# Another order of the first two instances, a place of its own for one difference, and codebook work a step later

**Trace summary.** One profiled execution on the slowest core, in us unless ns is written; L12 is line 12 of the kernel. 1 busy time (PEld: TensorE's weight loads), 2 busy tenths in 40 slices (PEclk: granted clock), 3 DMA queues, 4 the chain that ended last, 5 costly groups with the idle time before them and its releaser, 6 DMA issues.

```text
span 1471.6 us, 37072 instructions
## 1 busy us (share of the span) xinstructions
PE 1460.8 (99%) x15683; PEld 1263.5 (86%) x15683; DVE 1091.5 (74%) x1507; ACT 727.9 (49%) x1330; POOL 752.6 (51%) x532
## 2 busy tenths in 40 slices
PE   8999999999999999999999999999999999999999
PEld 8778888888888888888999999999888888888887
DVE  7788778687786877874488889888676677667663
ACT  6766776766766667666333333343443222222221
POOL 6567777777777777776344444463443112112100
PEclk9999999999999999999999999999999999999999
DMA  3111011101111011111434334346474244244230
GB/s 150 58 45 37 30 45 44 44 32 36 44 45 44 30 37 45 45 44 37 155 126 143 130 129 138 134 160 216 159 235 130 77 143 130 73 132 143 73 116 30
DMA packets 106646, 134.75 MB, mean 92 GB/s; under 512 B 6128, under 2 KB 89328, under 8 KB 105968
## 3 DMA queue, kind: packets, MB, share of 16 engines
q1 hardware_dynamic: 105904, 132.23, 27.1%
q10 hardware_dynamic: 576, 0.16, 0.0%
HBM read 86.23 MB, written 46.14 MB: 90 GB/s over the span
## 4 chain that ended last, share of the span: by engine, by line
PE 96%; DVE 1%; issue 1%; POOL 1%; ACT 1%; DVEq 0%; ACTq 0%; POOLq 0%
PE bank L650 40%; PE bank L893 24%; PE bank L661 22%; PE bank L849 4%; PE bank L769 3%; PE bank L921 1%; PE bank L614 1%; POOL xs_lo L1422 1%; PE bank L939 1%; PE bank L593 0%; PE bank L950 0%; PE bank L907 0%; PE bank L638 0%; DVE thr L1555 0%; DVE thr L1554 0%
## 5 line engine op out<-in xcount | busy, mean ns | idle before, releaser
L650 PE MATMUL bank<-xs_hi,wa 128*128 128x512 f32 x1792 | 564.2, 392 | 2.6 <-DVE wa L1526 1.6
L1432 POOL TENSOR_TENSOR accr<-accr,sqst 128x512 f32<-128x512 f32 x248 | 351.2, 1426 | 155.6 <-ACT sqst L1123 112.9
L650 PEld LDWEIGHTS bank<-xs_hi,wa 128*128 128x128 f32 x1792 | 336.3, 188 | 76.4 <-issue 2.3
L650 PE MATMUL bank<-xs_lo,wa 128*128 128x512 f32 x896 | 348.8, 389 | 0.0
L661 PE MATMUL bank<-wv,xs_hi 128*128 128x256 f32 x1792 | 323.6, 283 | 0.1
L893 PE MATMUL bank<-ot,wo_main 128*128 128x512 f32 x1344 | 316.6, 392 | 0.0
L893 PEld LDWEIGHTS bank<-ot,wo_main 128*128 128x128 f32 x1344 | 249.5, 188 | 52.6
L661 PEld LDWEIGHTS bank<-wv,xs_hi 128*128 128x128 f32 x1792 | 279.7, 192 | 2.0 <-issue 1.6
L661 PE MATMUL bank<-wv,xs_lo 128*128 128x256 f32 x896 | 253.6, 283 | 0.0
L1526 DVE TENSOR_TENSOR wa<-wraw,wa 128x256 fp32r<-128x256 f32 (+1 forms) x160 | 158.9, 993 | 97.7 <-ACT wa L1039 96.0
L1244 ACT ACTIVATE ot<-bank,vec 128x256 fp32r<-128x256 f32 x256 | 100.3, 476 | 239.0 <-PE bank L893 146.1
(11 more groups left out here) (221 smaller groups left out, 1733.1 us busy)
## 6 DMA issues: line engine op xcount, KB each, us to landing
values_b<-v_spill SPq DMA_DIRECT2D x62, 512.0 KB, 4.7
wraw<-in_wqk SPq DMA_DIRECT2D x32, 512.0 KB, 3.5
v_spill<-vo SPq DMA_DIRECT2D x64, 256.0 KB, 2.3
v_spill<-sqst SPq DMA_DIRECT2D x64, 256.0 KB, 2.4
score_spill<-sqst SPq DMA_DIRECT2D x32, 256.0 KB, 2.0
wraw<-in_wv SPq DMA_DIRECT2D x16, 512.0 KB, 5.0
wraw<-score_spill SPq DMA_DIRECT2D x16, 512.0 KB, 4.0
accr<-in_wo SPq DMA_DIRECT2D x16, 512.0 KB, 5.6
```

What stands on the lines that cost most here:

```text
L650: ins = pe.matmul(dst[:, :], wa[:, col:col + P], xpart[:, j - 1, kt, n * CH:(n + 1) * CH], start=(first and k == 0), stop=(k == 5), skip_g ...
L1432: pool.tensor_tensor(a, a, sq_slot(count), ALU.add).then_inc(acc_done, 1)
```

**Timings so far.**

| | before |
|---|---|
| median of 3 runs | 1476.97 us (1475.43 to 1477.54) |
| the profiled execution | 1473.42 us |
| its span in the profile | 1471.6 us |
| TensorE busy | 1460.8 us (99%) |
| VectorE busy | 1091.5 us (74%) |
| ScalarE busy | 727.9 us (49%) |
| GpSimd busy | 752.6 us (51%) |

**Computes.**

```
h = einsum('bct,bcd->bdt', x, cond_weights[condition])     # "mixing"
q = h @ Wq + bq ; k = h @ Wk + bk ; v = h @ Wv + bv         # 512 -> 4096
q, k = rms_norm(q, gq), rms_norm(k, gk)
x = x + softmax(q k^T / sqrt(128)) v @ Wo + bo              # per head
delta = lora_B @ lora_A * scale                             # "lora"
cb = codebook / max|codebook|
thresholds = (cb[:-1] + cb[1:]) * 0.5
idx = searchsorted(thresholds, (weight + delta) / scale_g)  # 63 levels
w_eff = (cb[idx] ...) * scale_g + delta
x = x + experts(x @ w_eff.T)
```

**Patch.** On TensorE, instance 0 runs `p6` ahead of `p5` and puts `p1` and `p2` of instance 1 ahead of its own `p3`, and instance 1 runs `p6` ahead of `p5` as all later ones do. The parts of ScalarE, VectorE and GpSimd in the first two instances are put in another order. Difference 4 of group 2 gets columns of `qk` of its own in place of `sqst`, and so waits for no earlier reader. The sort of the thresholds and the first value move from instances 4 and 5 to 5 and 6; the levels that instances 5 and 6 held go to 27 and 45. The two lora matrices are loaded ahead of the weights and have semaphores of their own, so that the lora product doesn't wait for the weights. What is computed stays the same.

```diff
--- before.py
+++ after.py
@@ -71,7 +71,7 @@
 
 
 def levels_qk(s):
-    return 0 if s < 5 or s > 58 else 2 if s > 6 and s % 6 == 1 else 1
+    return 0 if s < 7 or s > 58 else 2 if s % 6 == 1 or s in (27, 45) else 1
 
 
 def levels_v(s):
@@ -165,6 +165,7 @@
         b12 = (sqst[:, 0, :], snap[:, 2, :], sqst[:, 0, :], qk[:, 3584:4096])
         tt = ({j: sqst[:, j, :] for j in (1, 2, 3, 4)},
               {j: qreg[:, 1536 + j * 512:2048 + j * 512] for j in (1, 2, 3, 4)})
+        tt_of = [tt[0], tt[1], {**tt[0], 4: qk[:, 2560:3072]}, tt[1]]
 
 
         blk = {(name, par): qk[:, (2 * i + par) * 512:(2 * i + par + 1) * 512]
@@ -265,7 +266,7 @@
                  (1, "t2"), (1, "t3"), (1, "t4"), (1, "l3"), (2, "l1"), (2, "l2"), (2, "t1"), (2, "t2"), (2, "t3"), (2, "l3"),
                  (2, "t4"), (3, "l1"), (3, "l2"), (3, "t1"), (3, "t2"), (3, "t3"), (3, "l3"), (3, "t4"))
         T_LO = ((0, 5), (1, 5), (0, 6), (1, 6), (0, 7), (1, 7), (0, 4), (1, 4),
-                (2, 5), (2, 6), (3, 5), (3, 6), (2, 7), (3, 7), (2, 4), (3, 4))
+                (2, 5), (2, 6), (2, 7), (2, 4), (3, 5), (3, 6), (3, 7), (3, 4))
 
         def x_act_at(g, r):
             return X_ACT.index((g, r)) + 1
@@ -281,6 +282,7 @@
         ld_vec = sem("ld_vec")
         ld_code = sem("ld_code")
         ld_quant = [sem("ld_quant0"), sem("ld_quant1")]
+        ld_lora = [sem("ld_lora0"), sem("ld_lora1")]
         ld_awr = sem("ld_awr")
         ld_ffn = sem("ld_ffn")
         ld_raw = sem("ld_raw")
@@ -424,9 +426,9 @@
             load_raw(1)
             sp.wait_ge(mixed, 4 * KI)
             sp.wait_ge(t_lo, 16)
+            sp.dma_start(la[0][0:RANK], lora_a).then_inc(ld_lora[0], 16)
+            sp.dma_start(lbt[0][0:RANK], lora_bt).then_inc(ld_lora[0], 16)
             sp.dma_start(qv[0], w2[:, 0:1024]).then_inc(ld_quant[0], 16)
-            sp.dma_start(la[0][0:RANK], lora_a).then_inc(ld_quant[0], 16)
-            sp.dma_start(lbt[0][0:RANK], lora_bt).then_inc(ld_quant[0], 16)
 
             def load_v_raw(g, half):
                 if g == 0 and half == 0:
@@ -515,9 +517,9 @@
                 store_v(s, 22, c22_done)
                 if u == 1:
                     sp.wait_ge(stat_done, 1)
+                    sp.dma_start(la[1][0:RANK], lora_a).then_inc(ld_lora[1], 16)
+                    sp.dma_start(lbt[1][0:RANK], lora_bt).then_inc(ld_lora[1], 16)
                     sp.dma_start(qv[1], w2[:, 1024:2048]).then_inc(ld_quant[1], 16)
-                    sp.dma_start(la[1][0:RANK], lora_a).then_inc(ld_quant[1], 16)
-                    sp.dma_start(lbt[1][0:RANK], lora_bt).then_inc(ld_quant[1], 16)
                 if s + 1 < N_ST:
                     store_v(s + 1, 11, c11_done)
                 else:
@@ -790,28 +792,24 @@
             mix_group(2)
             for s in range(N_QK):
                 if s == 0:
+                    p6(s)
                     p5(s)
-                    p6(s)
                     p7(s)
                     mix_group(3)
                     p4(s)
-                    p3(s)
                     p1(s + 1)
                     p2(s + 1)
+                    p3(s)
                     continue
-                if s == 1:
-                    p5(s)
-                    p6(s)
-                else:
-                    p6(s)
-                    p5(s)
+                p6(s)
+                p5(s)
                 p1(s + 1)
                 p7(s)
                 if s % 2 == 0:
                     scores(s // 2 - 1)
                 p2(s + 1)
                 if s in (3, 4):
-                    pe.wait_ge(ld_quant[0], 48)
+                    pe.wait_ge(ld_lora[0], 32)
                     pe.wait_ge(lora_zero, 1)
                     pe.wait_ge(kept, s - 2)
                     lora(s - 3)
@@ -862,7 +860,7 @@
                 if s == N_QK + 1:
                     norm_sums()
                 if s == N_QK + 2:
-                    pe.wait_ge(ld_quant[1], 48)
+                    pe.wait_ge(ld_lora[1], 32)
                     pe.wait_ge(lora_zero, 2)
                     pe.wait_ge(var_ready, 2)
                     lora(2)
@@ -1083,7 +1081,7 @@
                 kt, cols = g % 2, slice(g // 2 * CH, (g // 2 + 1) * CH)
                 j = {5: 1, 6: 2, 7: 3, 4: 4}[slot]
                 act.wait_ge(x_dve, x_dve_at(g, f"t{j}"))
-                act.activation(xs_hi[:, slot - 1, kt, cols], tt[g % 2][j], ACT.Copy).then_inc(t_hi, 1)
+                act.activation(xs_hi[:, slot - 1, kt, cols], tt_of[g][j], ACT.Copy).then_inc(t_hi, 1)
 
             def keep_a1(s):
                 act.wait_ge(p_done[1], s + 1)
@@ -1151,19 +1149,21 @@
             difference(1, 6)
             split_qk(7, 0)
             difference(0, 7)
+            split_qk(4, 0)
             difference(1, 7)
             x_block(2, 0)
             x_block(2, 3)
             x_block(2, 1)
             x_block(2, 2)
-            split_qk(4, 0)
             difference(0, 4)
+            keep_a2(0)
             difference(1, 4)
-            keep_a2(0)
+            difference(2, 5)
+            difference(2, 6)
             split_qk(3, 0)
-            difference(2, 5)
             keep_a3(0)
-            difference(2, 6)
+            difference(2, 7)
+            difference(2, 4)
             x_block(3, 0)
             x_block(3, 3)
             x_block(3, 1)
@@ -1187,7 +1187,6 @@
                 if s >= 1:
                     keep_a3(s)
                 else:
-                    difference(2, 7)
                     difference(3, 7)
                 if s % 2 == 1 and h + 1 < H:
                     split_qk(7, h + 1)
@@ -1196,7 +1195,6 @@
                     split_v(6, 0)
                 keep_a1(s + 1)
                 if s == 0:
-                    difference(2, 4)
                     difference(3, 4)
                     split_qk(1, 1)
                 act.wait_ge(c22_done, s + 1)
@@ -1419,7 +1417,7 @@
             def t_low(g, slot):
                 kt, cols = g % 2, slice(g // 2 * CH, (g // 2 + 1) * CH)
                 pool.wait_ge(t_hi, t_at(g, slot))
-                pool.tensor_tensor(xs_lo[:, slot - 1, kt, cols], tt[g % 2][{5: 1, 6: 2, 7: 3, 4: 4}[slot]],
+                pool.tensor_tensor(xs_lo[:, slot - 1, kt, cols], tt_of[g][{5: 1, 6: 2, 7: 3, 4: 4}[slot]],
                                    xs_hi[:, slot - 1, kt, cols].bitcast(F32), ALU.subtract).then_inc(t_lo, 1)
 
             def add_square(count, kind, n):
@@ -1592,8 +1590,8 @@
             def difference(g, j):
 
 
-                t = tt[g % 2]
-                if g >= 2:
+                t = tt_of[g]
+                if g == 3 or (g == 2 and j != 4):
                     dve.wait_ge(t_lo, t_at(g - 2, {1: 5, 2: 6, 3: 7, 4: 4}[j]))
                 if j == 1:
                     dve.wait_ge(x_act, x_act_at(g, 1))
@@ -1702,18 +1700,17 @@
             difference(1, 4)
             x_low(1, 2)
             low_qk(7, 0)
+            low_qk(4, 0)
+            x_low(2, 0)
+            x_low(2, 3)
+            for j in (1, 2, 3):
+                difference(2, j)
+            x_low(2, 2)
+            difference(2, 4)
+            block_11(0)
             dve.wait_ge(ld_vec, 16)
             dve.tensor_tensor(vec[:, :, 3], vec[:, :, 3], vec[:, :, 4], ALU.mult).then_inc(vec_ready, 1)
-            block_11(0)
-            x_low(2, 0)
-            x_low(2, 3)
-            difference(2, 1)
-            low_qk(4, 0)
-            difference(2, 2)
             low_qk(3, 0)
-            difference(2, 3)
-            x_low(2, 2)
-            difference(2, 4)
             block_22(0)
             x_low(3, 0)
             x_low(3, 3)
@@ -1728,13 +1725,13 @@
                     block_12(s - 1)
                 if s == 3:
                     code_steps()
-                if s == 4:
+                if s == 5:
                     code_order(NCODE // 2)
                 if s == 2:
                     dve.wait_ge(t_lo, 16)
                     dve.memset(lora_pad[0], 0.0).then_inc(lora_zero, 1)
                     code_scales(0)
-                if s == 5:
+                if s == 6:
                     first_level(0)
                 if s == 59:
                     straight_through(0)
@@ -1759,6 +1756,8 @@
                 if s + 1 < N_QK:
                     block_11(s + 1)
                 if s in (3, 4):
+                    if s == 3:
+                        dve.wait_ge(ld_quant[0], 16)
                     normalised(s - 3)
                 if s == 2:
                     code_scales(1)
@@ -1856,7 +1855,7 @@
                     variances()
                     dve.memset(lora_pad[1], 0.0).then_inc(lora_zero, 1)
                 if u == 2:
-                    dve.wait_ge(ld_quant[1], 48)
+                    dve.wait_ge(ld_quant[1], 16)
                     normalised(2)
                 if u == 29:
                     invert(0)
```

**Effect.** Run time stayed within half a per cent, down by 0.4%.

| | before | changed |
|---|---|---|
| median of 6 runs | 1477.35 us (1475.43 to 1478.05) | 1470.91 us (1470.25 to 1472.45) |
| span of the profiled execution | 1471.6 us | 1469.1 us |
| TensorE busy | 1460.8 us | 1461.4 us |

The ratio is 0.996, with a 95% interval of 0.9947 to 0.9973: faster by 6.4 us at the medians. The two profiled executions are only 2.5 us apart. Where the other 3.9 us come from is the puzzle of this case.

The account below looks back on a forecast made before the run. TensorE, busy 99% of the span, was taken to bound the kernel. Waits of 0.87 + 1.8 + 1.5 + 1.0 = 5.2 us, less 0.2, gave 5.0 us off: 1472.0 us, 8 in 10 between 1469.8 and 1474.6.

Parts of the forecast that it names:

- TensorE bounds the kernel, and only its waits can pay: Whole kernel: TensorE is busy 99% of the span, so only removing its waits can save time.
- The wait of 0.87 us ahead of product 7: First instance: with product 6 ahead of product 5 the accumulator copy hides under product 5; 0.87 us goes.
- The wait of 1.89 us for the fourth mixing group: Opening: the last difference of group 2 ends about 2.6 us earlier, so 1.8 us of this wait goes.
- stretched operations of GpSimd: GpSimd's remainders: 0.2 us taken off the saving because they stretch.
- The wait of 1.59 us for the next head's weights: Opening: the weight remainder is asked for six matmuls later, its feeders moved forward; 1.5 us goes.
- The wait of 1.7 us of lora's second product: Lora's second product waits for a score copy behind the codebook sort; with the sort a step later this goes.
- 0.7 us comes back at instance 5: The moved sort, 5.7 us, stands ahead of the block sum product 3 of instance 5 needs; 0.7 us back.
- The moved levels land in steps with slack: Levels moved to 27 and 45: expected to fall in steps with slack; no term in the sum.
- the forecast 1.0: Sort and levels: the term of 1.0 us saved in the sum, with 0.7 us expected back.
- The sum, 5.0 us: Whole kernel: 5.2 us of waits removed, less 0.2 for stretched GpSimd remainders, 5.0 us off.
- The strongest way to the other side: GpSimd's eight reordered remainders, the sort and doubled levels hold TensorE for more than is saved: 1478.5 us; slower 0.04.

**Why the prediction was right in its direction and range, and wrong in its sum.**

The main cause of the measured 6.4 us is shorter waits of TensorE in the first two instances, and the half clock that mostly no longer follows one of them. It has two parts. The smaller is the one that was forecast from the trace: at equal full clock the kernel before runs in 1473.4 us and the changed one in 1470.7, 2.7 us less, and the two traces are 2.5 us apart. The larger was not forecast: in 33 of its 45 runs that were recorded with a clock the kernel before had a lower mean clock and took 1476.8 us, 3.4 us more than in the rest, so that its median lay there; the changed kernel had it in 2 of 6, at 1472.35 us. 2.7 and 3.4 are 6.1 of the 6.4.

How those 3.4 us arise was seen in the kernel before with the sort and the levels alone moved, which has the same opening: the wait ahead of the fourth mixing group was 3.07 us instead of 1.89, and after it TensorE was granted half its clock for 3.4 us, so that the group's 32 matmuls took 5.43 us instead of 3.81. So about half of the 3.4 us is clock (1.6) and most of the rest a later start of the group (1.45), for which VectorE's remainders of weights were slower. The changed kernel's own two kinds of runs lie only 1.6 us apart (4 and 2 runs), which is the clock alone. That clock is lost because TensorE had nothing to do was shown by giving it something: with eleven matmuls whose results nobody reads put into the two waits ahead of that group in the kernel before, all 12 runs kept the full clock, against 5 of 23 without them. The median fell from 1476.69 to 1474.71 us, though the interval of the ratio (0.9986 to 1.0003) still includes no change. The Trainium skill says it under "TensorE: Matmul & The Clock Gate", Part 1: "the default state is throttled, and activity releases the throttle." By that sentence, the trace agrees: the level fell after a wait and came back while TensorE computed.

- TensorE bounds the kernel, and only its waits can pay. Right: it is busy 99% before and after, and every step between the traces is at a wait. What the sentence left out is that a wait costs more than its length when the clock falls behind it.
- The wait of 0.87 us ahead of product 7 goes with product 6 ahead of product 5. Right about the wait, no gain by itself: TensorE only came 0.9 us earlier to the next wait. With TensorE's order alone changed the next wait was 2.75 us and the time 1476.29 us against 1476.65.
- The wait of 1.89 us for the fourth mixing group shrinks by 1.8 us, as the last difference of group 2 ends 2.6 us earlier. This step failed. In the changed kernel that difference started at 26.85 instead of 27.08 us and the wait was 2.57 us; the first two waits together gave 0.23 us, not 2.7. The operations taken out of its way were rightly counted, but the three remainders of weights left ahead of it were taken at their short times (0.68, 0.94 and 0.41 us) and took 4.00 us together. The prediction had allowed 0.2 us for stretched operations of GpSimd; it was VectorE's that stretched, by 2 us. With the remainder for weight 4 put behind the difference, it started at 24.19, the wait was 0.20 us and the time 1469.34 us; 1.2 us of that earlier start came ahead of the moved operation, from a run in which the first remainder was short. Held against the frequent kind of run, in which the remainders are slow before as well, the step did better: the difference started at 26.85 instead of 28.53 us and the mixing group at 27.63 instead of 29.31, 1.7 us earlier.
- The wait of 1.59 us for the next head's weights goes. Right: by its place in TensorE's order the changed kernel goes from 0.23 to 2.10 us ahead there.
- The wait of 1.7 us of lora's second product goes, and 0.7 us comes back at instance 5. The first half is right (2.29 to 3.93 us ahead). The second named the wrong place: the sort took 5.1 us in instance 5 (80.88 to 85.99 us) and TensorE didn't wait. What came back, 1.3 us, came between 100 and 600 us, 0.4 to 0.5 us of it at each of the two instances that got a second level. "The moved levels land in steps with slack" was wrong: two new waits of 0.3 us ahead of score products appear in that stretch, behind VectorE's long additions (2.2 us each). With the opening changed and the sort and levels left where they were, nothing came back over the same stretch (1.18 to 1.26 us ahead throughout). So sort and levels together gave 0.3 us of the forecast 1.0 in the trace, and none between the timed runs at full clock (1470.71 without them, 1470.74 with them). Moved alone, with the old opening, they gave the 1.0 us in the trace (1.7 us at the lora product, 0.7 back), with 1475.32 us against 1476.65, a difference that the noise covers.
- The sum, 5.0 us, was twice what the waits gave (2.5 in the trace). It had no term for what parts the median from the profiled execution: 3.4 us, of them 1.6 of lost clock and 1.45 of a later start of the mixing group. The time of 1470.91 us lies in the range by luck, because the two errors stand against each other. The strongest way to the other side, waits on GpSimd's remainders, didn't come: no such wait is in the changed kernel.

The place of its own for the difference wasn't tried apart. In the changed kernel's trace GpSimd had read the old place by 24.28 us and the difference started at 26.85, straight behind the operation before it, so there it bought nothing; in the kernel with the remainder moved the margin is 0.06 us (24.13 and 24.19). The earlier loads of the two lora matrices weren't tried apart either; no wait of TensorE for such a load is in either trace.

**What to carry to other kernels.**

Read the granted clock of every timed run beside its time, and ask whether the profiled execution is of the frequent kind: here the profile of the kernel before was 3.4 us better than its median, and a sum of its waits could not hold what the change did. Where the limiting engine is TensorE, the longest single wait can be worth more than the sum says: here one of 2.5 to 3.1 us was in a part of the runs followed by 3.4 us at half clock (1.6 us more), and waits of 0.9 and 1.2 us with a product between them never were (none of 11 runs). Filling such a wait with matmuls that nobody needs kept the clock in 12 of 12 runs, though nothing got shorter. Taking one wait away moves the next: judge an order by where the last input of the next stage is ready, not by how many operations stand before it.

**What the runs showed of the hardware.**

- Operations of VectorE with both inputs in SBUF lasted 0.68 us or 1.4 to 1.7 us for the same 128x512, while those with one input in a bank stayed at 0.68. Which of the two it is hangs on who started first. GpSimd's timeline, kernel before (VectorE's remainder started at 17.24 and took 0.68):

```profile
16.02 1.31 POOL L1422 TENSOR_TENSOR xs_lo<-qreg,xs_hi 128x512 fp32r<-128x512 f32 x1
17.27 1.79 POOL L1422 TENSOR_TENSOR xs_lo<-sqst,xs_hi 128x512 fp32r<-128x512 f32 x1
```

and the changed kernel (it started at 17.40 and took 1.60, to 19.00):

```profile
17.18 1.27 POOL L1420 TENSOR_TENSOR xs_lo<-sqst,xs_hi 128x512 fp32r<-128x512 f32 x1
18.42 1.73 POOL L1420 TENSOR_TENSOR xs_lo<-qreg,xs_hi 128x512 fp32r<-128x512 f32 x1
```

  Started 0.03 us ahead of GpSimd's, VectorE's ran through and GpSimd's took 1.79 instead of 1.3; started 0.22 us behind, it ended 0.55 us after GpSimd's did. So a quarter of a microsecond between the two starts turned 0.68 into 1.60 us. All eight traces agree: in four VectorE started 0.03 to 0.08 us ahead and took 0.68 us; in four it started 0.12 to 0.39 us behind, took 1.44 to 1.69 us and ended 0.55 to 0.56 us after GpSimd's. The Trainium skill says under "SBUF — State Buffer", Who interferes with whom, that a VectorE instruction with two SBUF inputs contends with a GpSimd instruction that reads SBUF, and that issue order decides who blocks; these rows agree.
- A lost clock lasted 3.4 us and cost 1.6 us over the 32 matmuls that fell into it (5.43 less 3.81). How often it came: in 33 of 45 runs of the kernel before and 9 of 11 with the sort and the levels alone moved (3.07 us of wait where the loss was seen, 1.89 in a run without it), 8 of 10 with TensorE's order alone changed (2.75 us in its trace, which kept the clock), 3 of 6 with only the opening changed (2.54 us), 2 of 6 in the changed kernel (2.57 us), none of 11 with only the vector engines' orders of the opening changed (1.18 us), and none of 4 in the changed kernel with a remainder moved behind the difference (0.20 us). In no trace was the clock lost behind a wait of 1.9 us or less. After waits of 2.57 and 2.75 us two traces kept the clock, and after 2.54 us a third lost it; what decides that stays open.
